# Softmax attention in a hybrid network: second pass by four heads, first pass by head pairs

## Chip, cores and metric

The kernel runs on one core of a Trainium2 chip. The metric is the device time of one execution in microseconds, the median of several runs; lower is better.

## The reference, cut to what matters

The network sends 8 sequences of 512 tokens and 128 features through eight residual blocks (a Mamba block in two directions, experts, linear attention, experts, retention, a transformer block with experts, a latent attention, the transformer block again). Three of them hold softmax attention with 16 heads of 8 features:

```python
# transformer block (L1_ffn), twice
scores = jnp.einsum('bhqd,bhkd->bhqk', q, k) / jnp.sqrt(jnp.float32(HD))
attn_w = jax.nn.softmax(scores, axis=-1)
ctx = jnp.einsum('bhqk,bhkd->bhqd', attn_w, v)
...
# latent attention (L1_attn_b), once, causal
scores = jnp.einsum('bhqd,bhkd->bhqk', q, k) * scale
causal = jnp.triu(jnp.ones((s, s), dtype=bool), k=1)
scores = jnp.where(causal[None, None], -jnp.inf, scores)
attn = jax.nn.softmax(scores, axis=-1)
out = jnp.einsum('bhqk,bhkd->bhqd', attn, v)
```

## The kernel before

Two sequences are in work at a time, one in each of two slots; each slot has its own working memory and four PSUM banks of 128 x 512 float32. A slot walks through a list of steps, and a static schedule, made from the estimated lengths in `LENGTH`, interleaves the sections of both slots' steps into one order that every engine follows; the slots are about half the network apart, so that one slot's attention meets the other's Mamba, expert or retention steps. The softmax is done in two passes. The first (`row_max`) computes the scores of one head by query tiles into four banks, and VectorE reduces each to its negated row maxima, which then become three extra rows of the stacked queries. The second (`attend`) computes the transposed scores of two heads into banks 0 and 1, ScalarE takes the exponential of both, and TensorE multiplies the probabilities by the values (a column of ones gives the sums) into bank 2 or 3, where every head has a group of 32 partitions; `kt` counts the four key tiles. The scores of a turn wait for the exponential of the turn before it in the same slot.

Of the kernel before, what the change touches and what calls it, by code (L numbers as in the profile page):

```python
# [46 lines left out]
def layout(sections):  # L47
# [75 lines left out]
    "row_max": {"bank0": 1, "bank1": 1, "bank2": 1, "bank3": 1},  # L123
    "max_rows": {"max_parts": 1, "max_out": 16, "max_stacked": 32, "bank0": 1},
    "attend_first": {"multiplied": 3, "bank1": 4},
    "attend": {"multiplied": 4, "bank1": 4},
    "attend_turn2": {"multiplied": 4, "gathered": 1, "bank1": 4, "bank2": 1},
    "attend_turn3": {"multiplied": 4, "gathered": 1, "bank1": 4, "bank3": 1},
# [13 lines left out]
    "ret_pair_first": 2, "ret_pair": 2, "ret_out": (2, 6, 13), "attn_in": 9, "lat_in": (6, 3, 6), "row_max": (1.2, 1.2), "max_rows": 6,  # L142
    "attend_first": (1.2, 1.8, 1.8, 1.8), "attend": (1.8, 1.8, 1.8, 1.8), "attend_turn2": (1.8, 1.8, 1.8, 2.4), "attend_turn3": (1.8, 1.8, 1.8, 2.4), "attended": 5,
# [4 lines left out]
def schedule():  # L148

    mamba = [("norm", 0), ("mamba_in", 0)]  # L150
    for d in range(2):
        mamba += [("mamba_dir", d)] + [("scan_first" if n < 2 else "scan", (d, n)) for n in range(NS)] + [("mamba_out", d)]
    mamba += [("combine", 0)]
    steps = [("load", 0)] + mamba
    experts0 = [("norm", 0), ("moe0_in", 0)]
    experts0 += [("moe0" if e else "moe0_first", e) for e in range(E)] + [("moe0_out", 0)]
    linear = [("norm", 0), ("linear", 0), ("project", ("lin_Wo", "lin_bo", 1.0, "X"))]
    retention = [("norm", 0), ("ret_in", 0), ("stack", 0)]
    retention += [("ret_pair" if p else "ret_pair_first", p) for p in range(HP)]
    retention += [("ret_out", 0), ("project", ("ret_Wo", None, 0.5, "X"))]  # L160
    def attention(causal):
        part = [("stack", 0)] + [("row_max", (h, causal)) for h in range(H)] + [("max_rows", 0)]
        kinds = {0: "attend_first", 2: "attend_turn2", 4: "attend_turn3", 6: "attend_turn2"}
        part += [(kinds.get(a2, "attend"), (a2, causal)) for a2 in range(HP)]
        return part + [("attended", causal)]

    experts1 = [("norm", 0), ("attn_in", 0)] + attention(False) + [("project", ("f_Wo", "f_bo", 1.0, "W"))]
    experts1 += [("moe1_in", 0)] + [("moe1" if e else "moe1_first", e) for e in range(E)] + [("moe1_out", 0)]
    latent = [("norm", 0), ("lat_in", 0)] + attention(True) + [("project", ("lat_wo", "lat_bo", 1.0, "X"))]
    steps += experts0  # L170
    steps += linear
    steps += experts0
    steps += retention
    rest = len(steps)
    steps += experts1
    steps += latent
    steps += experts1
    steps.insert(rest, ("rest", 0))
    return steps + [("store", 0)]
# [113 lines left out]
def network(nc, x, wts, rows, consts, tables, out):  # L293
# [3 lines left out]
    with stack:  # L297
# [23 lines left out]
        maskb = sb("maskb", [P, 2, P], BF16)  # L321
        half_ident = sb("half_ident", [P, 2, P], BF16)
        half_mask = sb("half_mask", [P, 2, P], BF16)
        selb = sb("selb", [3 * 2 * NS, 2 * NS], BF16)
# [1009 lines left out]
        def row_max_t(c, s, arg):  # L1334
            h, causal = arg
            if h == 0:
                pe.wait_ge(c.sem("stacked"), c.past("stacked"))
            r = head_rows(h, NSTACK)
            for qt in range(NT):
                n = (qt + 1) * P if causal else T  # L1340
                pe.wait_ge(c.drained(qt), c.fill_before(qt))
                last = pe.matmul(bank(s, qt)[:, 0:n], stacks(s, QS)[r, h // 2, qt * P:(qt + 1) * P],  # L1342
                                 stacks(s, KS)[r, h // 2, 0:n], start=True, stop=not causal)
                if causal:
                    last = pe.matmul(bank(s, qt)[:, qt * P:n], identb[:, :], maskb[:, 0, :], start=False, stop=True)
                last.then_inc(c.fills(qt), 1)
                if qt == 1:
                    yield

        def row_max_v(c, s, arg):  # L1350
            h, causal = arg
            for qt in range(NT):
                n = (qt + 1) * P if causal else T
                v.wait_ge(c.filled(qt), c.fill(qt))
                v.tensor_reduce(minus_max(s)[:, qt, h:h + 1], bank(s, qt)[:, 0:n], AXX, ALU.max, negate=True).then_inc(c.drains(qt), 1)  # L1355
                if qt == 1:
                    yield

        def max_rows_v(c, s, arg):
            for b in range(4):  # L1360
                v.wait_ge(c.drained(b), c.fill_past(b))
            split3(c, minus_max(s), [max_parts(s)[:, :, k, :] for k in range(3)],
                          ar(s, NMR, NT * H).rearrange("p (t h) -> p t h", t=NT)).then_inc(c.raises("max_parts"), 1)
# [26 lines left out]
        pair_probs = lambda s, kt, n: halves(ar(s, PROBS + 2 * T * (kt % 2), 2 * T))[:, :, 0:n]  # L1390

        def attend_t(c, s, arg):

            a2, causal = arg
            if a2 == 0:
                pe.wait_ge(c.sem("max_stacked"), c.past("max_stacked"))
                pe.wait_ge(c.drained(0), c.fill_before(0))
            for kt in range(NT):
                q0 = query_tiles(causal, kt)
                pe.wait_ge(c.drained(1), c.fill_before(1, kt))  # L1400
                for par in range(2):
                    r = head_rows(par, NMAX)
                    last = pe.matmul(bank(s, par)[:, 0:T - q0], stacks(s, KS)[r, a2, kt * P:(kt + 1) * P],  # L1403
                                     stacks(s, QS)[r, a2, q0:T], start=True, stop=not causal)
                if causal:
                    for half in range(2):
                        n = 64 * (half + 1)
                        for par in range(2):
                            r = slice(64 * par, 64 * par + 64)
                            last = pe.matmul(bank(s, par)[:, 0:n], half_ident[r, half, :], half_mask[r, half, 0:n],  # L1410
                                             start=False, stop=half == 1)
                last.then_inc(c.fills(1), 1)
                if kt:
                    pair_values(c, s, a2, kt - 1, causal)
                elif a2:
                    pair_values(c, s, a2 - 1, NT - 1, causal)
                if kt == NT - 1 and a2 and a2 % 2 == 0:
                    turn_group(c, s, a2 // 2 - 1)
                if kt < NT - 1:
                    yield  # L1420

        def pair_values(c, s, a2, kt, causal):

            b = 2 + a2 // 2 % 2
            if a2 % 2 == 0 and kt == 0:
                pe.wait_ge(c.drained(b), c.fill_before(b))
            q0 = query_tiles(causal, kt)
            for par in range(2):
                at = 32 * (2 * (a2 % 2) + par)
                last = pe.matmul(bank(s, b)[at:at + HD + 1, q0:T], vaug(s)[:, kt, 2 * a2 + par, :],  # L1430
                                 pair_probs(s, kt, T - q0)[:, par, :], start=kt == 0, stop=kt == NT - 1,
# [27 lines left out]
        def attend_s(c, s, arg):  # L1459

            a2, causal = arg
            for kt in range(NT):
                n = T - query_tiles(causal, kt)
                a.wait_ge(c.filled(1), c.fill(1, kt))
                if a2 and kt == 0:
                    a.wait_ge(c.sem("multiplied"), c.past("multiplied"))
                elif a2:
                    a.wait_ge(c.sem("multiplied"), c.nth("multiplied", kt))
                elif kt >= 2:
                    a.wait_ge(c.sem("multiplied"), c.nth("multiplied", kt - 1))  # L1470
                a.activation(pair_probs(s, kt, n), both_banks(s, 0, n), ACT.Exp, scale=SCORE_SCALE).then_inc(c.drains(1), 1)  # L1471
                if kt == 1 and a2 and a2 % 2 == 0:
                    gather_s(c, s, a2 // 2 - 1)
                if kt < NT - 1:
                    yield

        def attend_v(c, s, arg):

            for _ in range(NT - 1):
                yield  # L1480
            divide_v(c, s, arg[0] // 2 - 1)

        def attended_t(c, s, causal):

            pe.wait_ge(c.drained(1), c.fill_past(1))
            pair_values(c, s, HP - 1, NT - 1, causal)
# [200 lines left out]
        attend = {kind: attend_t for kind in ("attend_first", "attend_turn2", "attend_turn3", "attend")}  # L1687
# [7 lines left out]
        WEIGHT_LOADS = (3 + 2 * 2 * 2) * 16  # L1695
# [15 lines left out]
        def _(sp):  # L1711
# [3 lines left out]
            for n, name in enumerate(("ident", "mask_k")):  # L1715
# [51 lines left out]
        def _(dve):  # L1767
# [11 lines left out]
            v.tensor_copy(maskb[:, 0, :], const("mask_q"))  # L1779
            v.tensor_copy(maskb[:, 1, :], const("mask_k"))  # L1780
            for half in range(2):
                v.tensor_copy(half_ident[:, half, :], half_stage(0, half))
                v.tensor_copy(half_mask[:, half, :], half_stage(1, half))
            dve.wait_ge(setup["A_exp"], 1)
# [185 lines left out]
```

## Time and profile before

| | |
|---|---|
| time, median of 3 runs | 7171.57 us (7169.78 to 7175.49) |
| profiled execution, its own time | 7179.2 us |
| span in the profile | 7177.4 us |
| granted TensorE clock, mean | 0.801 |
| PE matmul busy | 5241.3 us (73%) |
| DVE (VectorE) busy | 4036.7 us (56%) |
| ACT (ScalarE) busy | 2555.1 us (36%) |
| POOL (GpSimd) busy | 782.8 us (11%) |

PE is TensorE, PEld its weight loads. A float32 matmul leaves two records in the trace. The granted clock is a share of the full 2.4 GHz; 0.5 is the lower level of 1.2 GHz. Busy shares are averages over stages with different limits, so the chain of waits, followed back from the last instruction, says more of what ended last.

### The profile page before, as it was taken

The page shows a single profiled execution, that of the slowest core. Times are in us where ns is not written, and L with a number is a line of the kernel's source. Part 1 is how long each engine was busy: PE and PEld are TensorE (multiplying, and loading weights), DVE is VectorE, ACT ScalarE, POOL GpSimd, SP SyncE. Part 2 cuts the span into 40 slices and gives each one's busy share as a digit, 9 for nine tenths or more (in the row PEclk, how much of TensorE's full clock was granted, in tenths as well). Part 3 has the DMA queues.
Part 4 walks back from the last instruction along what each step waited for, and adds up shares of the span by engine and source line. Part 5 has one row for each costly group of instructions (what it writes and reads, how often), then busy time and mean ns, then how long its engine had stood idle before and what let it go on. Part 6 is the DMA issues. An engine that isn't in the chain of part 4 may idle for free.

```text
span 7177.4 us, 62225 instructions
## 1 busy us (share of the span) xinstructions
PE 5241.3 (73%) x22636; PEld 2393.2 (33%) x22636; DVE 4036.7 (56%) x8000; ACT 2555.1 (36%) x3394; POOL 782.8 (11%) x413
## 2 busy tenths in 40 slices
PE   4666777777876777777777678777787767777857
PEld 2232243333324233334232324323423423432423
DVE  5657665527654766635763576563666475654232
ACT  2322523354342442245224243324432435233413
POOL 2201200002100220001200021000220022000000
PEclk8776887788878787788788789768877868777968
DMA  1000001000001000100000000020000000010010
GB/s 70 0 17 16 0 17 30 15 4 17 14 1 32 2 1 17 30 14 4 17 14 17 17 1 17 2 43 4 6 12 14 17 17 1 17 30 15 2 30 2
DMA packets 54785, 106.79 MB, mean 15 GB/s; under 512 B 8128, under 2 KB 43712, under 8 KB 47936
## 3 DMA queue, kind: packets, MB, share of 16 engines
q1 hardware_dynamic: 54464, 102.66, 6.5%
q8 instruction: 184, 3.01, 0.2%
q14 instruction: 137, 1.12, 0.1%
HBM read 74.18 MB, written 28.44 MB: 14 GB/s over the span
## 4 chain that ended last, share of the span: by engine, by line
PE 45%; DVE 25%; issue 12%; ACT 11%; DMA 4%; POOL 3%; SPq 1%; DVEq 0%; POOLq 0%; ACTq 0%; PEldq 0%
PE bank L1430 6%; DVE arena L1355 5%; PE bank L1578 5%; PE bank L1342 5%; PE bank L1568 4%; ACT arena L1471 4%; PE bank L678 4%; PE bank L1403 3%; PE bank L913 3%; DVE arena L711 3%; PE bank L923 2%; DVE arena L706 1%; POOL arena L717 1%; ACT L1471 1%; DMA parts<-arena 1%
## 5 line engine op out<-in xcount | busy, mean ns | idle before, releaser
L1471 ACT ACTIVATE arena<-bank 128x1024 f32<-128x1024 f32 (+3 forms) x768 | 704.0, 917 | 729.4 <-PE bank L1403 471.9
L1355 DVE TENSOR_REDUCE arena<-bank 128x1 f32<-128x512 f32 (+3 forms) x1536 | 851.3, 618 | 187.0 <-PE bank L1342 121.6
L1342 PE MATMUL bank<-arena 48*128 48x512 bf16 (+3 forms) x1536 | 672.0, 503 | 272.2 <-DVE arena L1355 186.7
L717 POOL TENSOR_TENSOR arena<-arena 128x1024 f32<-128x1024 f32 x256 | 603.1, 2356 | 1682.6 <-DVE arena L711 1674.5
L1430 PE MATMUL bank<-arena 128*9 128x512 f32 (+3 forms) x3072 | 757.2, 573 | 8.4 <-ACT arena L1471 8.4
L711 DVE TENSOR_TENSOR_SCAN arena<-arena 128x1024 f32<-128x1024 f32 x256 | 687.8, 2687 | 58.4 <-ACT arena L691 50.9
L678 PE MATMUL bank<-arena,consts 128*128 128x512 f32 x1024 | 594.7, 712 | 71.7 <-POOL arena L717 71.6
L440 POOL TENSOR_TENSOR small<-small,mhalf 128x4 f32<-128x4 f32 x120 | 122.0, 1017 | 4665.2 <-DVE small L425 4664.5
L1568 PE MATMUL bank<-arena,weights 128*128 128x512 f32 x1024 | 525.7, 642 | 77.1 <-ACT arena L1587 77.0
L1403 PE MATMUL bank<-arena 51*128 51x512 bf16 (+2 forms) x1536 | 301.2, 381 | 305.4 <-ACT arena L1471 240.2
L1578 PEld LDWEIGHTS bank<-weights,arena 128*128 128x128 f32 x4096 | 484.0, 195 | 75.6 <-issue 73.8
L1578 PE MATMUL bank<-weights,arena 128*128 128x128 f32 x4096 | 494.9, 279 | 16.3 <-DVE arena L1599 16.3
L1599 DVE SCALAR_TENSOR_TENSOR arena<-bank,arena 128x128 f32<-128x128 f32 x512 | 143.8, 344 | 592.1 <-PE bank L1578 592.1
L1587 ACT ACTIVATE arena<-bank,weights 128x512 f32<-128x512 f32 x512 | 345.4, 686 | 348.2 <-PE bank L1568 342.4
L1342 PEld LDWEIGHTS bank<-arena 48*128 48x128 bf16 x1536 | 138.3, 102 | 761.7 <-DVE arena L1355 454.8
L706 DVE TENSOR_TENSOR arena<-arena,bank 128x1024 f32<-128x1024 f32 x256 | 309.3, 1208 | 113.1 <-PE bank L666 112.8
L691 ACT ACTIVATE arena<-arena,weights 128x511 f32<-128x511 f32 x512 | 340.7, 714 | 78.6 <-DVE arena L711 54.9
L1403 PEld LDWEIGHTS bank<-arena 51*128 51x128 bf16 x1536 | 76.0, 94 | 806.1 <-ACT arena L1471 619.3
L945 DVE SCALAR_TENSOR_TENSOR arena<-bank,weights,arena 128x512 f32<-128x512 f32 x256 | 190.1, 750 | 249.5 <-PE bank L913 232.6
L678 PEld LDWEIGHTS bank<-arena,consts 128*128 128x128 f32 x1024 | 212.7, 222 | 319.4 <-issue 193.4
L697 ACT COPY arena<-bank 128x512 f32<-128x512 f32 x256 | 148.1, 579 | 460.7 <-PE bank L666 416.7
L1568 PEld LDWEIGHTS bank<-arena,weights 128*128 128x128 f32 x1024 | 184.9, 200 | 362.3 <-ACT arena L1587 243.6
(287 smaller groups left out, 6681.3 us busy)
## 6 DMA issues: line engine op xcount, KB each, us to landing
parts<-arena SPq DMA_DIRECT2D x128, 192.0 KB, 3.1
arena<-parts SPq DMA_DIRECT2D x128, 192.0 KB
arena<-parts SPq DMA_DIRECT2D x128, 128.0 KB
weights<-in_wts SPq DMA_DIRECT2D x1, 9213.0 KB, 27.9
arena<-in_tables SPq DMA_DIRECT2D x32, 256.0 KB, 2.9
arena<-parts SPq DMA_DIRECT2D x128, 64.0 KB
X<-in_x SPq DMA_DIRECT2D x8, 256.0 KB, 3.1
out<-X SPq DMA_DIRECT2D x8, 256.0 KB, 2.3
```

The costliest lines, as they stand in the source:

```text
L678: last = pe.matmul(bank(s, 2 + h)[:, :], I, BX(s, n)[:, h, :], start=n == 0, stop=n == NS - 1)
L706: v.tensor_tensor(BX(s, n), halves(ar(s, DX, 1024)), bank(s, 0)[:, :].unsqueeze(1).to_broadcast([P, 2, T]), ALU.mult).then_inc(c.drains(0), 1)
L711: v.tensor_tensor_scan(flat, ar(s, RING + 1024 * (n % 2), 1024), flat, 0.0, ALU.mult, ALU.add).then_inc(c.raises("state"), 1)
L717: g.tensor_tensor(BX(s, n), BX(s, n), CB(s, n).unsqueeze(1).to_broadcast([P, 2, T]), ALU.mult).then_inc(c.raises("state_c"), 1)
L1342: last = pe.matmul(bank(s, qt)[:, 0:n], stacks(s, QS)[r, h // 2, qt * P:(qt + 1) * P], stacks(s, KS)[r, h // 2, 0:n], start=True, stop=not ...
L1355: v.tensor_reduce(minus_max(s)[:, qt, h:h + 1], bank(s, qt)[:, 0:n], AXX, ALU.max, negate=True).then_inc(c.drains(qt), 1)
L1403: last = pe.matmul(bank(s, par)[:, 0:T - q0], stacks(s, KS)[r, a2, kt * P:(kt + 1) * P], stacks(s, QS)[r, a2, q0:T], start=True, stop=not ...
L1430: last = pe.matmul(bank(s, b)[at:at + HD + 1, q0:T], vaug(s)[:, kt, 2 * a2 + par, :], pair_probs(s, kt, T - q0)[:, par, :], start=kt == 0, ...
L1471: a.activation(pair_probs(s, kt, n), both_banks(s, 0, n), ACT.Exp, scale=SCORE_SCALE).then_inc(c.drains(1), 1)
L1568: pe.matmul(bank(s, j % 2)[:, :], w("We1", e * H1 + j * P, P), ar(s, OT1, T), start=True, stop=True).then_inc(c.fills(j % 2), 1)
L1578: last = pe.matmul(bank(s, 2)[:, t * P:(t + 1) * P], h1(s, e, j)[:, t * P:(t + 1) * P], w("We2", (e * 4 + j) * P, P), start=j == 0, stop=j ...
L1587: a.activation(h1(s, e, j), bank(s, j % 2)[:, :], ACT.Gelu, bias=w("be1", e * 4 + j, 1)).then_inc(c.drains(j % 2), 1)
```

## The change

The first pass takes the two heads of a pair together: their scores go into two neighbouring banks, and one reduce reads both; two such pairs of banks take turns. The causal mask of the first pass is added by two halves of 64 rows, as in the second pass. The second pass takes four heads (`q`) in eight turns: for each key tile two head pairs (`two`), each with scores and exponential as before, and then the four heads' value matmuls of the key tile before, one behind the other in the four column groups. The probabilities of four heads need twice the room, and their second buffer is that of the queries. The step list, its counts and its lengths follow.

```diff
 LENGTH = {
-    ... "row_max": (1.2, 1.2), "max_rows": 6,
-    "attend_first": (1.2, 1.8, 1.8, 1.8), "attend": (1.8, 1.8, 1.8, 1.8), "attend_turn2": (1.8, 1.8, 1.8, 2.4), "attend_turn3": (1.8, 1.8, 1.8, 2.4), "attended": 5,
+    ... "row_max": (2.3, 2.3), "max_rows": 6,
+    "attend_first": 8 * (1.5,), "attend_turn2": 7 * (1.5,) + (2.1,), "attend_turn3": 7 * (1.5,) + (2.1,), "attended": 5,
...
         def row_max_t(c, s, arg):
...
             for qt in range(NT):
                 n = (qt + 1) * P if causal else T
-                pe.wait_ge(c.drained(qt), c.fill_before(qt))
-                last = pe.matmul(bank(s, qt)[:, 0:n], stacks(s, QS)[r, h // 2, qt * P:(qt + 1) * P],
-                                 stacks(s, KS)[r, h // 2, 0:n], start=True, stop=not causal)
+                k = qt % 2
+                pe.wait_ge(c.drained(2 * k + 1), c.fill_before(2 * k + 1, qt // 2))
+                for par in range(2):
+                    r = head_rows(par, NSTACK)
+                    last = pe.matmul(bank(s, 2 * k + par)[:, 0:n], stacks(s, QS)[r, a2, qt * P:(qt + 1) * P],
+                                     stacks(s, KS)[r, a2, 0:n], start=True, stop=not causal)
                 if causal:
-                    last = pe.matmul(bank(s, qt)[:, qt * P:n], identb[:, :], maskb[:, 0, :], start=False, stop=True)
-                last.then_inc(c.fills(qt), 1)
+                    for half in range(2):
+                        for par in range(2):
+                            r = slice(64 * par, 64 * par + 64)
+                            last = pe.matmul(bank(s, 2 * k + par)[:, qt * P + 64 * half:n], half_ident[r, half, :],
+                                             half_mask_q[r, half, 64 * half:P], start=False, stop=half == 1)
+                last.then_inc(c.fills(2 * k + 1), 1)
                 if qt == 1:
                     yield
 
         def row_max_v(c, s, arg):
...
-                v.tensor_reduce(minus_max(s)[:, qt, h:h + 1], bank(s, qt)[:, 0:n], AXX, ALU.max, negate=True).then_inc(c.drains(qt), 1)
+                v.tensor_reduce(minus_max(s)[:, qt, 2 * a2:2 * a2 + 2], both_banks(s, k, n), AXX, ALU.max,
+                                negate=True).then_inc(c.drains(2 * k + 1), 1)
...
-        pair_probs = lambda s, kt, n: halves(ar(s, PROBS + 2 * T * (kt % 2), 2 * T))[:, :, 0:n]
+        quad_probs = lambda s, kt, two, n: ar(s, (PROBS, QF)[kt % 2] + 2 * T * two, 2 * T).rearrange("p (b t) -> p b t", b=2)[:, :, 0:n]
 
         def attend_t(c, s, arg):
...
+                for two in range(2):
+                    a2 = 2 * q + two
+                    pe.wait_ge(c.drained(1), c.fill_before(1, 2 * kt + two))
+                    for par in range(2):
+                        r = head_rows(par, NMAX)
+                        last = pe.matmul(bank(s, par)[:, 0:T - q0], stacks(s, KS)[r, a2, kt * P:(kt + 1) * P],
+                                         stacks(s, QS)[r, a2, q0:T], start=True, stop=not causal)
...
+                    last.then_inc(c.fills(1), 1)
+                    if two:
+                        if kt:
+                            quad_values(c, s, q, kt - 1, causal)
+                        elif q:
+                            quad_values(c, s, q - 1, NT - 1, causal)
+                        if kt == NT - 1 and q:
+                            turn_group(c, s, q - 1)
                     yield
 
-        def pair_values(c, s, a2, kt, causal):
+        def quad_values(c, s, q, kt, causal):
 
-            b = 2 + a2 // 2 % 2
-            if a2 % 2 == 0 and kt == 0:
+            b = 2 + q % 2
+            if kt == 0:
                 pe.wait_ge(c.drained(b), c.fill_before(b))
             q0 = query_tiles(causal, kt)
-            for par in range(2):
-                at = 32 * (2 * (a2 % 2) + par)
-                last = pe.matmul(bank(s, b)[at:at + HD + 1, q0:T], vaug(s)[:, kt, 2 * a2 + par, :],
-                                 pair_probs(s, kt, T - q0)[:, par, :], start=kt == 0, stop=kt == NT - 1,
+            for k in range(4):
+                last = pe.matmul(bank(s, b)[32 * k:32 * k + HD + 1, q0:T], vaug(s)[:, kt, 4 * q + k, :],
+                                 quad_probs(s, kt, k // 2, T - q0)[:, k % 2, :], start=kt == 0, stop=kt == NT - 1,
                                  skip_group_check=True)
             last.then_inc(c.raises("multiplied"), 1)
 
         def attend_s(c, s, arg):
...
+                for two in range(2):
+                    a.wait_ge(c.filled(1), c.fill(1, 2 * kt + two))
+                    if two == 0:
+                        if q and kt == 0:
+                            a.wait_ge(c.sem("multiplied"), c.past("multiplied"))
+                        elif q:
+                            a.wait_ge(c.sem("multiplied"), c.nth("multiplied", kt))
+                        elif kt >= 2:
+                            a.wait_ge(c.sem("multiplied"), c.nth("multiplied", kt - 1))
+                    a.activation(quad_probs(s, kt, two, n), both_banks(s, 0, n), ACT.Exp, scale=SCORE_SCALE).then_inc(c.drains(1), 1)
+                    if kt == 1 and two == 0 and q:
+                        gather_s(c, s, q - 1)
                     yield
```

## Rows read from the trace of the kernel before

**Rows 1.** Groups by line and form: shapes, count; busy us, mean ns; idle before, releaser.
```profile
L1355 DVE TENSOR_REDUCE arena<-bank 128x1 f32<-128x512 f32 x1152 | 714.1, 686 | 132.3 <-PE bank L1342 121.6 <-PE bank L1345 9.3
L1430 PE MATMUL bank<-arena 128*9 128x512 f32 x2304 | 638.5, 635 | 0.8 <-ACT arena L1471 0.8
...
L1355 DVE TENSOR_REDUCE arena<-bank 128x1 f32<-128x384 f32 x128 | 70.3, 550 | 27.2 <-PE bank L1345 27.0
```

**Rows 2.** Timeline, last second pass: start us, length us, what [idle before <-releaser].
```profile
7038.69 1.63 PE L1430 MATMUL bank<-arena 128*9 128x512 f32 x4
...
7040.25 0.39 PE L1403 MATMUL bank<-arena 51*128 51x512 bf16 x2
...
7040.57 1.03 PE L1430 MATMUL bank<-arena 128*9 128x512 f32 x4
7040.68 1.02 ACT L1471 ACTIVATE arena<-bank 128x1024 f32<-128x1024 f32 x1 [0.86 <-PE bank L1403]
```

**Rows 3.** The page's chain that ended last: share of the span by line.
```profile
PE bank L1430 6%; DVE arena L1355 5%; PE bank L1578 5%; PE bank L1342 5%; PE bank L1568 4%; ACT arena L1471 4%; PE bank L678 4%; PE bank L1403 3%; PE bank L913 3%; DVE arena L711 3%; PE bank L923 2%; DVE arena L706 1%; POOL arena L717 1%; ACT L1471 1%; DMA parts<-arena 1%
```

More of the change, by code:

```diff
@@ L122 @@
                "bank2": 1, "bank3": 1},
-    "row_max": {"bank0": 1, "bank1": 1, "bank2": 1, "bank3": 1},
+    "row_max": {"bank1": 2, "bank3": 2},
     "max_rows": {"max_parts": 1, "max_out": 16, "max_stacked": 32, "bank0": 1},
[L125 to L128, printed above, removed]
+    "attend_first": {"multiplied": 3, "bank1": 8},
+    "attend_turn2": {"multiplied": 4, "gathered": 1, "bank1": 8, "bank2": 1},
+    "attend_turn3": {"multiplied": 4, "gathered": 1, "bank1": 8, "bank3": 1},
     "attended": {"multiplied": 1, "gathered": 1, "context": 1, "bank3": 1},
@@ L141 @@
     "moe0_in": (19, 9, 6), "moe0_first": 4, "moe0": (2, 2), "moe0_out": (3.5, 7), "linear": (9, 4, 4), "project": (2, 3), "ret_in": (11, 6), "stack": (7, 7),
-    "ret_pair_first": 2, "ret_pair": 2, "ret_out": (2, 6, 13), "attn_in": 9, "lat_in": (6, 3, 6), "row_max": (1.2, 1.2), "max_rows": 6,
-    "attend_first": (1.2, 1.8, 1.8, 1.8), "attend": (1.8, 1.8, 1.8, 1.8), "attend_turn2": (1.8, 1.8, 1.8, 2.4), "attend_turn3": (1.8, 1.8, 1.8, 2.4), "attended": 5,
+    "ret_pair_first": 2, "ret_pair": 2, "ret_out": (2, 6, 13), "attn_in": 9, "lat_in": (6, 3, 6), "row_max": (2.3, 2.3), "max_rows": 6,
+    "attend_first": 8 * (1.5,), "attend_turn2": 7 * (1.5,) + (2.1,), "attend_turn3": 7 * (1.5,) + (2.1,), "attended": 5,
     "moe1_in": (6, 8, 1), "moe1_first": 4, "moe1": (3.5, 3.5), "moe1_out": (5, 8), "store": 2, "rest": 5,
@@ L161, in attention @@
     def attention(causal):
-        part = [("stack", 0)] + [("row_max", (h, causal)) for h in range(H)] + [("max_rows", 0)]
-        kinds = {0: "attend_first", 2: "attend_turn2", 4: "attend_turn3", 6: "attend_turn2"}
-        part += [(kinds.get(a2, "attend"), (a2, causal)) for a2 in range(HP)]
+        part = [("stack", 0)] + [("row_max", (a2, causal)) for a2 in range(HP)] + [("max_rows", 0)]
+        kinds = ("attend_first", "attend_turn2", "attend_turn3", "attend_turn2")
+        part += [(kinds[q], (q, causal)) for q in range(H // 4)]
         return part + [("attended", causal)]
@@ L320, in network @@
         identb = sb("identb", [P, P], BF16)
-        maskb = sb("maskb", [P, 2, P], BF16)
         half_ident = sb("half_ident", [P, 2, P], BF16)
         half_mask = sb("half_mask", [P, 2, P], BF16)
+        half_mask_q = sb("half_mask_q", [P, 2, P], BF16)
         selb = sb("selb", [3 * 2 * NS, 2 * NS], BF16)
@@ L1334, in row_max_t @@
         def row_max_t(c, s, arg):
-            h, causal = arg
-            if h == 0:
+            a2, causal = arg
+            if a2 == 0:
                 pe.wait_ge(c.sem("stacked"), c.past("stacked"))
-            r = head_rows(h, NSTACK)
+                for b in (0, 2):
+                    pe.wait_ge(c.drained(b), c.fill_before(b))
             for qt in range(NT):
                 n = (qt + 1) * P if causal else T
-                pe.wait_ge(c.drained(qt), c.fill_before(qt))
-                last = pe.matmul(bank(s, qt)[:, 0:n], stacks(s, QS)[r, h // 2, qt * P:(qt + 1) * P],
-                                 stacks(s, KS)[r, h // 2, 0:n], start=True, stop=not causal)
-                if causal:
-                    last = pe.matmul(bank(s, qt)[:, qt * P:n], identb[:, :], maskb[:, 0, :], start=False, stop=True)
-                last.then_inc(c.fills(qt), 1)
+                k = qt % 2
[4 more added lines that the diff above has]
+                                     stacks(s, KS)[r, a2, 0:n], start=True, stop=not causal)
+                if causal:
+                    for half in range(2):
[4 more added lines that the diff above has]
+                last.then_inc(c.fills(2 * k + 1), 1)
                 if qt == 1:
@@ L1350, in row_max_v @@
         def row_max_v(c, s, arg):
-            h, causal = arg
+            a2, causal = arg
             for qt in range(NT):
                 n = (qt + 1) * P if causal else T
-                v.wait_ge(c.filled(qt), c.fill(qt))
-                v.tensor_reduce(minus_max(s)[:, qt, h:h + 1], bank(s, qt)[:, 0:n], AXX, ALU.max, negate=True).then_inc(c.drains(qt), 1)
+                k = qt % 2
+                v.wait_ge(c.filled(2 * k + 1), c.fill(2 * k + 1, qt // 2))
+                v.tensor_reduce(minus_max(s)[:, qt, 2 * a2:2 * a2 + 2], both_banks(s, k, n), AXX, ALU.max,
+                                negate=True).then_inc(c.drains(2 * k + 1), 1)
                 if qt == 1:
@@ L1359, in max_rows_v @@
         def max_rows_v(c, s, arg):
-            for b in range(4):
+            for b in (1, 3):
                 v.wait_ge(c.drained(b), c.fill_past(b))
@@ L1389, in network @@
         gathered = lambda s, g: ar(s, TMP + T * (g % 2), T)[0:GROUP_ROWS, :]
-        pair_probs = lambda s, kt, n: halves(ar(s, PROBS + 2 * T * (kt % 2), 2 * T))[:, :, 0:n]
+        quad_probs = lambda s, kt, two, n: ar(s, (PROBS, QF)[kt % 2] + 2 * T * two, 2 * T).rearrange("p (b t) -> p b t", b=2)[:, :, 0:n]
         def attend_t(c, s, arg):
-            a2, causal = arg
-            if a2 == 0:
+            q, causal = arg
+            if q == 0:
                 pe.wait_ge(c.sem("max_stacked"), c.past("max_stacked"))
@@ L1399, in attend_t @@
                 q0 = query_tiles(causal, kt)
-                pe.wait_ge(c.drained(1), c.fill_before(1, kt))
-                for par in range(2):
[L1402 to L1419, printed above, removed]
+                for two in range(2):
[5 more added lines that the diff above has]
+                                         stacks(s, QS)[r, a2, q0:T], start=True, stop=not causal)
+                    if causal:
+                        for half in range(2):
+                            n = 64 * (half + 1)
+                            for par in range(2):
+                                r = slice(64 * par, 64 * par + 64)
+                                last = pe.matmul(bank(s, par)[:, 0:n], half_ident[r, half, :], half_mask[r, half, 0:n],
+                                                 start=False, stop=half == 1)
+                    last.then_inc(c.fills(1), 1)
[6 more added lines that the diff above has]
+                            turn_group(c, s, q - 1)
@@ L1420, in attend_t @@
                     yield
-        def pair_values(c, s, a2, kt, causal):
-            b = 2 + a2 // 2 % 2
-            if a2 % 2 == 0 and kt == 0:
+        def quad_values(c, s, q, kt, causal):
+            b = 2 + q % 2
+            if kt == 0:
                 pe.wait_ge(c.drained(b), c.fill_before(b))
             q0 = query_tiles(causal, kt)
-            for par in range(2):
-                at = 32 * (2 * (a2 % 2) + par)
-                last = pe.matmul(bank(s, b)[at:at + HD + 1, q0:T], vaug(s)[:, kt, 2 * a2 + par, :],
-                                 pair_probs(s, kt, T - q0)[:, par, :], start=kt == 0, stop=kt == NT - 1,
+            for k in range(4):
+                last = pe.matmul(bank(s, b)[32 * k:32 * k + HD + 1, q0:T], vaug(s)[:, kt, 4 * q + k, :],
+                                 quad_probs(s, kt, k // 2, T - q0)[:, k % 2, :], start=kt == 0, stop=kt == NT - 1,
@@ L1459, in attend_s @@
         def attend_s(c, s, arg):
-            a2, causal = arg
+            q, causal = arg
             for kt in range(NT):
                 n = T - query_tiles(causal, kt)
[L1464 to L1474, printed above, removed]
+                for two in range(2):
[10 more added lines that the diff above has]
+                        gather_s(c, s, q - 1)
                     yield
         def attend_v(c, s, arg):
-            for _ in range(NT - 1):
+            for _ in range(2 * NT - 1):
                 yield
-            divide_v(c, s, arg[0] // 2 - 1)
+            divide_v(c, s, arg[0] - 1)
         def attended_t(c, s, causal):
             pe.wait_ge(c.drained(1), c.fill_past(1))
-            pair_values(c, s, HP - 1, NT - 1, causal)
+            quad_values(c, s, H // 4 - 1, NT - 1, causal)
             turn_group(c, s, H // 4 - 1)
@@ L1686, in network @@
         SYNC = {"lat_in": lambda c, s, arg: tables_y(c, s, 2), "max_rows": max_rows_y, "stack": stack_y, "ret_in": lambda c, s, arg: tables_y(c, s, 0)}
-        attend = {kind: attend_t for kind in ("attend_first", "attend_turn2", "attend_turn3", "attend")}
+        attend = {kind: attend_t for kind in ("attend_first", "attend_turn2", "attend_turn3")}
         TENSOR.update(attend)
@@ L1694, in network @@
         PAIRS = x.shape[0]
-        WEIGHT_LOADS = (3 + 2 * 2 * 2) * 16
+        WEIGHT_LOADS = (3 + 3 * 2 * 2) * 16
         def half_stage(n, half):
@@ L1714, in _ @@
             sp.dma_start(Rt[:, :], rows.to_broadcast([P, R_WIDTH])).then_inc(setup["weights_loaded"], 16)
-            for n, name in enumerate(("ident", "mask_k")):
+            for n, name in enumerate(("ident", "mask_k", "mask_q")):
                 at = C_AT[name][0]
@@ L1778, in _ @@
             v.tensor_copy(sel8b[:, :], const("sel8")[0:3 * E, :])
-            v.tensor_copy(maskb[:, 0, :], const("mask_q"))
-            v.tensor_copy(maskb[:, 1, :], const("mask_k"))
             for half in range(2):
@@ L1783, in _ @@
                 v.tensor_copy(half_mask[:, half, :], half_stage(1, half))
+                v.tensor_copy(half_mask_q[:, half, :], half_stage(2, half))
             dve.wait_ge(setup["A_exp"], 1)
```

## The prediction

> No single engine bounds the stages that change. In the second pass a pair of heads goes scores, exponential, next scores through one pair of banks, and undisturbed one such turn takes 1.51 us: the scores 0.39 us, then the 1.02 us exponential, with the value matmuls (1.03 us) hidden beside it [rows 2]. When the other sequence has TensorE work, or the clock is at its lower level (1.63 us for the same four value records), the value matmuls end last; 6% of the chain of waits, about 430 us, is theirs, and 5% each, about 360 us, is the first pass's reduces and its matmuls [rows 3].
>
> The change moves no arithmetic away. It puts four heads' value matmuls where two were, so two turns share one block. Four records of one head pair, 635 ns each on average [rows 1], already overlap to 1.03 us; I estimate 1.3 us for four heads in place of 2.06 us, 37% less, or 160 us of the 430 us. Half of that I give back, because the exponential chain of 1.51 us a turn then ends last: 80 us stay.
>
> In the first pass two reduces become one over 1024 columns. From 550 ns at 384 and 686 ns at 512 columns [rows 1], 1.06 ns a column, one of 1024 should take about 1.23 us instead of 1.37 us: 10% of 360 us, 36 us. Its matmuls of two heads on different rows should overlap as the scores do, but the reduce mostly ends last there, so I count 20 us. Together about 136 us: 7172 - 136 = 7035 us.
>
> The strongest way to the other side: with less to do TensorE drops to its lower clock more often; four heads' values at about 1.9 us then outlast the exponential and cost some 0.6 us a turn, and an eighth of the 768 turns would be 58 us, which with the first pass's gain lost gives about 7230 us. The interleaving of the two sequences also shifts, either way.
>
> I predict 7035 us, range 6940 to 7160 us; faster by over 0.2%: 0.76, within 0.2%: 0.08, slower: 0.16.

## The result and the profile after

The change is faster, but by about a quarter of what was forecast.

| | before | after |
|---|---|---|
| median of 15 runs each | 7184.43 us (7169.78 to 7205.33) | 7146.49 us (7131.75 to 7164.98) |
| ratio, 95% interval | 1 | 0.995 (0.9941 to 0.9959) |
| span of the profiled execution | 7177.4 us | 7152.4 us |
| granted TensorE clock, mean | 0.801 | 0.754 |
| PE matmul busy | 5241.3 us | 4830.0 us |
| DVE busy | 4036.7 us | 3999.8 us |
| ACT busy | 2555.1 us | 2515.1 us |

TensorE is busy for 411 us less and the span is 25 us shorter. The groups by line and form of the kernel after that answer to [rows 1], with the scores of the second pass (L1416) added; columns as there:

```profile
L1365 DVE TENSOR_REDUCE arena<-bank 128x2 f32<-128x1024 f32 x576 | 667.2, 1215 | 97.4 <-PE bank L1346 91.5 <-remote 5.4
L1442 PE MATMUL bank<-arena 128*9 128x512 f32 x2304 | 439.2, 846 | 0.0
L1416 PE MATMUL bank<-arena 51*128 51x512 bf16 x1152 | 288.1, 493 | 404.0 <-ACT arena L1485 319.5 <-DMA arena<-maxima 76.4
L1365 DVE TENSOR_REDUCE arena<-bank 128x2 f32<-128x768 f32 x64 | 60.6, 946 | 7.7 <-PE bank L1352 7.2
```

Two reduces of 686 ns became one of 1215 ns. The value matmuls (L1442) are as many as before and busy for 200 us less, because four heads overlap; yet one record takes 846 ns where it took 635 ns. The scores, whose shape and count have not changed, take 493 ns each; before, their group read:

```profile
L1403 PE MATMUL bank<-arena 51*128 51x512 bf16 x1152 | 244.7, 411 | 228.7 <-ACT arena L1471 164.1 <-DMA arena<-maxima 64.5
```

An unchanged matmul that gets longer points at the clock. In the last second pass of the run the other slot has no work, so it shows the change by itself. Busy time of each engine in that stretch, before and then after (the fields: stretch, length, busy us of PE, PEld, DVE, ACT and POOL with counts, granted clock, DMA share, GB/s):

```profile
core 0: us, PE busy (x) PEld busy (x) DVE busy (x) ACT busy (x) POOL busy (x), PEclk, DMA share, GB/s
7032.40:7084.50 52.10, 47.04 (x202) 7.55 (x202) 1.65 (x6) 34.17 (x36) 0.00 (x0) 0.93 0.00 1
```

```profile
6992.00:7059.60 67.60, 48.33 (x202) 7.16 (x202) 1.65 (x6) 34.22 (x36) 0.00 (x0) 0.53 0.00 0
```

The same 202 matmul records and the same 34 us of exponentials take 67.6 us in place of 52.1 us, and the granted clock is 0.53 in place of 0.93. The timeline of two turns there after the change answers to [rows 2]:

```profile
7000.65 0.61 PE L1416 MATMUL bank<-arena 51*128 51x512 bf16 x2 [1.12 <-ACT arena L1485]
...
7001.19 1.89 PE L1442 MATMUL bank<-arena 128*9 128x512 f32 x8
7001.30 1.02 ACT L1485 ACTIVATE arena<-bank 128x1024 f32<-128x1024 f32 x1 [0.71 <-PE bank L1416]
...
7003.02 0.61 PE L1416 MATMUL bank<-arena 51*128 51x512 bf16 x2
7003.66 1.02 ACT L1485 ACTIVATE arena<-bank 128x1024 f32<-128x1024 f32 x1 [1.34 <-PE bank L1416]
...
7004.74 0.61 PE L1416 MATMUL bank<-arena 51*128 51x512 bf16 x2 [1.12 <-ACT arena L1485]
```

Two turns take 7004.74 - 7000.65 = 4.09 us; before, at the full clock, they took 2 x 1.51 = 3.02 us. The eight value records of four heads (1.89 us) now outlast the exponential (1.02 us), and the next scores wait for them. In the turn without values TensorE waits 1.12 us for the exponential; before, a pair's values filled every turn and the wait in that timeline was 0.16 us:

```profile
7041.76 0.39 PE L1403 MATMUL bank<-arena 51*128 51x512 bf16 x2 [0.16 <-ACT arena L1471]
```

The pass before the change began at the lower clock too. Its first turns and two windows of it, one ahead of the rise of the clock and one behind it:

```profile
7033.44 0.61 PE L1403 MATMUL bank<-arena 51*128 51x512 bf16 x2 [1.12 <-ACT arena L1471]
...
7033.98 1.88 PE L1430 MATMUL bank<-arena 128*9 128x512 f32 x4
...
7035.79 0.61 PE L1403 MATMUL bank<-arena 51*128 51x512 bf16 x2
...
7038.15 0.61 PE L1403 MATMUL bank<-arena 51*128 51x512 bf16 x2
```

```profile
7036.00:7038.70 2.70, 2.70 (x10) 0.23 (x9) 0.00 (x0) 1.02 (x1) 0.00 (x0) 0.50 0.00 0
7040.30:7084.50 44.20, 40.18 (x186) 6.84 (x184) 1.65 (x6) 30.11 (x32) 0.00 (x0) 1.00 0.00 1
```

At the lower clock two turns took 7038.15 - 7033.44 = 4.71 us before, against 4.09 us now, so at that level the new second pass is the shorter one. But in the old one, once it had values to multiply, TensorE did not wait at all at the lower clock (2.70 us busy of 2.70 us); 8 us after the start of the pass the clock was at 1.00, and it stayed there. In the new one TensorE waited 1.12 us 17 times in the 32 turns, and the clock was 0.53 over the pass. So the time is lost because the level stays low.

The other slot's work differs from stage to stage, but the clock is lower in each of the 24 second passes. Over the 24 second passes (each from its first exponential to the start of the copy of its last group, the windows' clocks weighted by length) it goes from 0.93 to 0.72, and their lengths add up to 2058 us before and 1959 us after; the 24 first passes go from 1546 to 1410 us. These stretches hold work of both slots, so the sums don't add up to the span.

The page's chain that ended last, after, answers to [rows 3]:

```profile
DVE arena L1365 8%; PE bank L1442 5%; ACT arena L1485 5%; PE bank L1591 5%; PE bank L1581 4%; PE bank L1416 4%; PE bank L912 3%; DVE arena L710 3%; PE bank L677 3%; PE bank L922 2%; POOL arena L716 2%; DVE arena L705 2%; POOL small L439 1%; DVE small L419 1%; PE bank L445 1%
```

The value matmuls still hold 5% of the chain (6% before), though they are 200 us less busy; the reduces went from 5% to 8%, and the first pass's matmuls, 5% before, are no longer among its lines.

### The profile page after: what moved, and what is told of

Read it like the earlier page. It is cut to its first block, busy times and chain, and to the rows that moved or that the text cites. A ratio compares the mean times of both kernels' runs of the same rounds, so it can differ in the third digit from the quotient of the medians.

```text
span 7152.4 us, 62053 instructions
## 1 busy us (share of the span) xinstructions
PE 4830.0 (68%) x23148; PEld 2347.8 (33%) x23148; DVE 3999.8 (56%) x7232; ACT 2515.1 (35%) x3359; POOL 780.1 (11%) x413
## 4 chain that ended last, share of the span: by engine, by line
PE 40%; DVE 29%; issue 12%; ACT 11%; POOL 4%; DMA 3%; SPq 1%; DVEq 0%; another core or an unknown queue 0%; POOLq 0%; ACTq 0%; PEldq 0%
DVE arena L1365 8%; PE bank L1442 5%; ACT arena L1485 5%; PE bank L1591 5%; PE bank L1581 4%; PE bank L1416 4%; PE bank L912 3%; DVE arena L710 3%; PE bank L677 3%; PE bank L922 2%; POOL arena L716 2%; DVE arena L705 2%; POOL small L439 1%; DVE small L419 1%; PE bank L445 1%
## 5 line engine op out<-in xcount | busy, mean ns | idle before, releaser
L1365 DVE TENSOR_REDUCE arena<-bank 128x2 f32<-128x1024 f32 (+3 forms) x768 | 787.5, 1081 | 145.8 <-PE bank L1346 91.5
L710 DVE TENSOR_TENSOR_SCAN arena<-arena 128x1024 f32<-128x1024 f32 x256 | 708.7, 2769 | 60.8 <-ACT arena L690 53.8
L1416 PE MATMUL bank<-arena 51*128 51x512 bf16 (+3 forms) x1536 | 357.1, 459 | 491.8 <-ACT arena L1485 406.8
L1346 PE MATMUL bank<-arena 48*128 48x512 bf16 (+3 forms) x1536 | 346.8, 467 | 493.1 <-DVE arena L1365 425.1
L1442 PE MATMUL bank<-arena 128*9 128x512 f32 (+3 forms) x3072 | 520.4, 761 | 2.2 <-ACT arena L1485 2.2
L1467 DVE RECIPROCAL arena<-bank 128x16 f32<-128x16 f32 x96 | 24.7, 257 | 737.7 <-PE bank L1451 737.7
L1416 PEld LDWEIGHTS bank<-arena 51*128 51x128 bf16 x1536 | 77.6, 97 | 957.9 <-ACT arena L1485 792.6
L912 PE MATMUL bank<-WT,weights 128*128 128x512 f32 x512 | 327.8, 774 | 10.5 <-DVE arena L944 10.5
L1346 PEld LDWEIGHTS bank<-arena 48*128 48x128 bf16 x1536 | 73.1, 99 | 776.0 <-DVE arena L1365 643.0
```

The lines of the kernel that those rows point to most:

```text
L710: v.tensor_tensor_scan(flat, ar(s, RING + 1024 * (n % 2), 1024), flat, 0.0, ALU.mult, ALU.add).then_inc(c.raises("state"), 1)
L912: pe.matmul(bank(s, 1 + j)[:, :], w("w1", e * H0 + j * P, P), WT[s][:, :], start=True, stop=True).then_inc(c.fills(1 + j), 1)
L1346: last = pe.matmul(bank(s, 2 * k + par)[:, 0:n], stacks(s, QS)[r, a2, qt * P:(qt + 1) * P], stacks(s, KS)[r, a2, 0:n], start=True, stop=no ...
L1365: v.tensor_reduce(minus_max(s)[:, qt, 2 * a2:2 * a2 + 2], both_banks(s, k, n), AXX, ALU.max, negate=True).then_inc(c.drains(2 * k + 1), 1)
L1442: last = pe.matmul(bank(s, b)[32 * k:32 * k + HD + 1, q0:T], vaug(s)[:, kt, 4 * q + k, :], quad_probs(s, kt, k // 2, T - q0)[:, k % 2, :], ...
```

## The experiments

Theory C (clock): with the value matmuls of two turns in one block, TensorE idles in the other turn, is granted the lower clock in the second pass, and loses there what the shorter work gives. Theory S (schedule): the shorter estimated lengths moved the other slot's work to worse places.

### The first pass alone

```diff
-    "row_max": (1.2, 1.2)
+    "row_max": (2.4, 2.4)
...
-                pe.wait_ge(c.drained(qt), c.fill_before(qt))
+                pe.wait_ge(c.drained(2 * k + 1), c.fill_before(2 * k + 1, qt // 2))
+                for par in range(2):
```

The rest of the first pass is as in the change, and the second pass as before.

> The first pass by head pairs alone; the second pass is the old one by two heads, and the estimated length of a first-pass section is 2.4, so that a head pair counts as much in the schedule as two heads did and the order of the two slots against each other stays that of the kernel before. Theory C (clock: the second pass by four heads leaves TensorE idle more, is granted the lower clock and loses there what its shorter TensorE work gives): the first pass carries the whole gain, the 24 first passes shrink in sum by some 100 us or more (with the change they went from 1546 to 1410 us), the clock in the second passes stays over 0.9, and the kernel takes 7050 to 7120 us, ratio 0.982 to 0.991, better than the change. Theory S (schedule: the shorter estimated lengths moved the other slot's work to worse places): the same first pass, 0.985 or so, but then the full change with the old lengths must be better still. Theory F (the first pass gives little where another engine ends last): 0.995 to 1.000.

Measured: 7106.73 us, ratio 0.9897 (0.9876 to 0.9919). The first passes add up to 1378 us, the clock of the second passes is 0.90 on average (0.84 to 0.97 in the single ones), and the lone last one takes what it took before:

```profile
6970.30:7022.00 51.70, 46.45 (x202) 7.52 (x202) 1.65 (x6) 34.17 (x35) 0.00 (x0) 0.94 0.00 1
```

The time lies in theory C's range; theory F falls. So the first pass gives 1.0%, twice the whole change. The second pass by four heads costs 0.5% on top of it (0.995 / 0.9897 = 1.005).

### The change with the old lengths

```diff
-    "row_max": (2.3, 2.3)
+    "row_max": (2.4, 2.4)
-    "attend_first": 8 * (1.5,), "attend_turn2": 7 * (1.5,) + (2.1,), "attend_turn3": 7 * (1.5,) + (2.1,)
+    "attend_first": (1.2,) + 7 * (1.8,), "attend_turn2": 7 * (1.8,) + (2.4,), "attend_turn3": 7 * (1.8,) + (2.4,)
```

> The whole change, but with estimated lengths that add up to the old ones, stage by stage (2.4 for a section of the first pass, 1.8 for one of the second, 2.4 for a last one), so that the two slots stand against each other in the schedule as before. Theory S: the lost gain comes back, 7020 to 7080 us, ratio 0.978 to 0.987. Theory C: the lengths matter little, 7120 to 7170 us, ratio 0.992 to 0.998, no better than the first pass alone, and the clock of the second passes is still at 0.5 to 0.85; the lone last second pass still takes some 67 us at 0.53.

Measured: 7134.9 us, ratio 0.9941 (0.9923 to 0.996); the change has 0.995 (0.9941 to 0.9959). The old lengths bring nothing back, so theory S falls as an explanation of the loss. The clock of the second passes is 0.79 on average (0.50 to 0.91 in the single ones); the lone one is as with the change:

```profile
6972.60:7040.30 67.70, 48.44 (x202) 7.18 (x202) 1.65 (x6) 34.20 (x36) 0.00 (x0) 0.53 0.00 1
```

With these lengths the steps stand in the order that they had with the first pass alone, so the two runs show the second pass by itself: the first passes are the same (1382 and 1378 us), the 24 second passes add up to 2159 us against 2114 us, and the kernel is 0.4% slower (0.9941 / 0.9897 = 1.004).

### The change with zero values in the empty turns

```diff
+                    if two == 0:
+                        keep_busy(c, s, q, kt, causal)
...
+        def keep_busy(c, s, q, kt, causal):
+            g = q - 1 if q and kt == 0 else q
+            b = 2 + g % 2
+            if g == q:
+                pe.wait_ge(c.drained(b), c.fill_before(b))
+            q0 = query_tiles(causal, kt)
+            for k in range(2):
+                pe.matmul(bank(s, b)[32 * k:32 * k + HD + 1, q0:T], zeros[:, :], const("decay", q0, T - q0),
+                          start=g == q and kt <= 1, stop=False, skip_group_check=True)
```

The stationary is all zeros, the moving operand a table of constants.

> The change, and in each turn that has no value matmuls TensorE also multiplies two heads' columns by a stationary of zeros and adds that to the value bank, four records of the same form as a pair's values before; the sums stay what they are. TensorE thus gets back the work per two turns that it had before. Theory C: the lone last second pass, 67.5 us at a granted clock of 0.53 with the change and 52.1 us at 0.93 before, goes back to 51 to 55 us at over 0.9; the second passes beside other work are granted over 0.85 instead of 0.65 to 0.86; the kernel gets faster than the change though it does more: 7080 to 7135 us, ratio 0.987 to 0.993. Theory S: added work on the most occupied engine can only cost, 768 turns by up to 0.5 us on half of them, 7150 to 7250 us; the lone pass stays at 67 us or gets longer.

Measured: 6969.76 us, ratio 0.9709 (0.9683 to 0.9735), better than theory C's own range: 2.4% faster than the change (0.9709 / 0.995 = 0.976), with 1536 matmul records more. The lone last second pass:

```profile
6831.60:6884.20 52.60, 47.81 (x266) 7.66 (x262) 1.65 (x6) 34.15 (x35) 0.00 (x0) 0.91 0.00 1
```

64 records more, 15 us less, clock 0.91. It too began at the lower clock; TensorE waited 1.12 us once, in its third turn, and the clock was high 10 us after its start. Its timeline, where L1445 is the zero values and L1455 the four heads' values:

```profile
6841.47 0.39 PE L1417 MATMUL bank<-arena 51*128 51x512 bf16 x2
...
6841.78 1.05 PE L1455 MATMUL bank<-arena 128*9 128x512 f32 x8
6841.90 1.02 ACT L1498 ACTIVATE arena<-bank 128x1024 f32<-128x1024 f32 x1 [0.49 <-PE bank L1417]
...
6842.98 0.39 PE L1417 MATMUL bank<-arena 51*128 51x512 bf16 x2
...
6843.30 1.03 PE L1445 MATMUL bank<-consts,zeros 128*9 128x512 f32 x4
```

A turn is 1.51 us again (6842.98 - 6841.47), and at the full clock four heads take 1.05 us where two take 1.03 us. The schedule is that of the change, so its stretches can be set side by side. A second pass beside other work, with the change and then with the zero values:

```profile
3150.30:3229.40 79.10, 60.25 (x302) 20.26 (x302) 20.27 (x69) 44.92 (x49) 3.02 (x3) 0.74 0.02 7
```

```profile
3102.80:3173.80 71.00, 61.83 (x366) 19.92 (x362) 20.24 (x69) 44.86 (x49) 3.02 (x3) 1.00 0.03 8
```

VectorE and ScalarE do the same there (20.2 and 44.9 us); the clock goes from 0.74 to 1.00 and the stretch from 79.1 to 71.0 us. Over all 24 second passes the clock is 0.91 on average (0.81 to 1.00 in the single ones), and the sum goes from 1959 to 1804 us, 155 us of the 175 us between the two spans (7152.4 and 6977.0 us); the first passes stay (1410 and 1407 us).

### The control: zero values where the clock holds already

```diff
                     pair_values(c, s, a2, kt - 1, causal)
+                    if kt % 2:
+                        keep_busy(c, s, a2, kt, causal)
...
```

This is the first pass alone, with the same number of zero records in the old second pass. No turn is empty there, so they stand behind a pair's values.

> Control for the zero values: the first pass by head pairs with the old second pass by two heads (7106.7 us), and there too four zero records for every two turns, behind the values of each odd key tile. In this second pass the clock was at 0.90 already. Theory C: work in itself helps nothing where the clock needs no holding; the kernel gets slower than without them, 7115 to 7230 us, ratio 0.991 to 1.007, and the lone last second pass, 51.7 us, gets no shorter. Theory Z (the zeros help by something else than the clock, such as the order of TensorE's queue): faster than 7106.7 us here too, by some per cent.

Measured: 7242.58 us, ratio 1.0075 (1.0058 to 1.0092), 1.8% slower than without the zeros (1.0075 / 0.9897 = 1.018), a little more than theory C's range allowed. The lone second pass goes from 51.7 to 62.6 us at a clock that was high before too:

```profile
7090.80:7153.40 62.60, 59.11 (x266) 10.80 (x266) 1.65 (x6) 34.18 (x36) 0.00 (x0) 0.96 0.00 1
```

The 24 second passes were granted 0.94 on average, 0.90 without the zeros. The zeros in themselves cost; here they paid only where they took the clock from a low level to a high one. That speaks against theory Z, though the zeros stand at another place in the turn than in the run before.

### Zero values with the old lengths

The lengths of the second experiment in the kernel of the third.

> The change with the zero values (6969.8 us), but with estimated lengths that add up to the old ones, so that the two slots stand against each other in the schedule as before. It tells what made that kernel 1.9% faster than the first pass alone although TensorE does as much per two turns there. If it was the schedule with shorter second passes, usable once the clock holds, this one falls back to that of the first pass alone, 7060 to 7120 us, ratio 0.984 to 0.992. If the lengths matter as little as without the zeros (7134.9 against 7146.5 us), it stays at 6950 to 7000 us, ratio 0.968 to 0.975, and the four column groups themselves gave it. Under theory C the second passes are granted over 0.87 either way, against 0.79 without the zeros, and it is faster than the 7134.9 us by over 0.5%.

Measured: 7059.81 us, ratio 0.9822 (0.9805 to 0.9838), second passes at 0.91 on average. The time is at the lower end of the first range (7060 us), its ratio just under it, and far from the second: 0.8% better than the first pass alone in the same schedule (0.9822 / 0.9897 = 0.992), which is the second pass by four heads with the clock held, and 1.2% worse than with the short lengths (0.9709 / 0.9822 = 0.988), which is the lengths, the only thing that differs. Without the zeros the same two sets of lengths gave 0.9941 and 0.995.

## Why the prediction was right in direction and wrong in size

The forecast was 7035 us, 136 us less than 7172 us; measured were 7146.49 against 7184.43 us, 38 us less. The main cause: in the second pass by four heads TensorE is granted the lower clock. With the change alone the 24 second passes ran at 0.72 of the full clock on average, before at 0.93; when matmuls by zeros filled the turns that have no value matmuls and the clock went back to 0.91, the kernel took 6969.76 us, ratio 0.9709 in place of 0.995, though it did more. Holding the clock was worth 2.4%, and 1.2% where the estimated lengths added up to the old ones (0.9822 in place of 0.9941). Below, a turn is the scores and the exponential of one head pair for one key tile, and the lone passes are the last ones of the run, when the other slot has no work.

- **What bounds a turn was right.** The forecast said that undisturbed the exponential chain sets a turn, and that beside other work or at the lower clock the value matmuls end last. Undisturbed at the full clock the chain is scores, exponential, next scores, 1.51 us a turn before, and again 1.51 us with four heads when the clock was held. Since that chain did not change, the new second pass could only gain beside other work or at the lower clock, as forecast. One reading was off: the 1.63 us given for two heads' values at the lower clock come from a row during which the clock rose. Wholly at that level they took 1.88 us, and a turn 2.35 us.
- **The cost of four heads' values was estimated too high.** The estimate was 1.3 us in place of 2.06 us for two pairs; at the full clock the eight records took 1.05 us, two heads' four records 1.03 us. The Trainium skill, in the section "Measured speedup vs the span model" of "TensorE: Matmul & The Clock Gate", gives 2.38 times for three column tiles side by side; that four heads here cost what two did agrees in kind. At the lower clock it was the same, 1.89 us for the eight records and 1.88 us for the four.
- **The step that failed: that half of the 160 us saved on the values would stay as a gain of 80 us.** It took the durations at the full clock and left the granted clock of the new second pass as it was. With the first pass changed alone the kernel took 7106.73 us (ratio 0.9897); with the second pass too, the ratio was 0.995. The new second pass thus cost 0.5%, some 38 us, instead of saving 80 us; with estimated lengths that add up to the old ones it cost 0.4% (0.9941), and the 24 second passes added up to 2159 us, at a clock of 0.79, against 2114 us at 0.90 with the first pass changed alone. Every turn used to hold a pair's value matmuls, and TensorE was busy 47.04 of 52.1 us in the lone second pass at a clock of 0.93. With the values of two turns in one block it waits 1.12 us in every second turn, is busy 48.33 of 67.6 us, and the clock was 0.53. At one and the same level the new second pass loses nothing (two turns take 3.02 us before and, with the zeros, after at the full clock; 4.71 us before and 4.09 us after at the lower one). What it loses is the rise: the lone first pass leaves the clock at 0.50 in either kernel; before, TensorE then had turns without any wait, and the clock was at 1.00 after 8 us; after the change it stayed low for nearly the whole pass.
- **The way to the other side was named, with the right mechanism and too small a reach.** Against itself the forecast said that TensorE, with less to do, would fall to the lower clock, that four heads' values at about 1.9 us would outlast the exponential, and that this costs some 0.6 us a turn. Measured were 1.89 us and (4.09 - 3.02) / 2 = 0.53 us a turn. This was given an eighth of the 768 turns; the clock was lower in each of the 24 second passes than in the one of the same number before, and as low as 0.50.
- **The first pass gave more than the 56 us forecast.** Alone, in the old order of the slots, it gave 1.03% of 7175.14 us, 74 us. The reduce over 1024 columns was forecast at 1.23 us and took 1.215 us. But two old reduces in a row took 1.20 us and not 1.37 us, because their records overlap (38.36 us for 64 of them in the lone first pass without a mask), and the new one took 1.13 us there (36.28 us for 32), so the saving was 5% and not 10%. Underrated were the first pass's matmuls, counted at 20 us, and most of all in the causal first pass: the lone one went from 38.6 to 27.3 us, where VectorE was busy for 29.96 us of it before and TensorE for 37.89 us. There the matmuls and the mask ended last, not the reduces; the lone first pass without a mask, where VectorE does bind, went only from 38.4 to 36.3 us. With the first pass changed alone the 8 causal first passes went from 516 to 442 us in sum, the 16 others from 1030 to 936 us; how much of the latter is the matmuls beside the other slot's work, no run separates. The two lone first passes before and then after, each time the causal one first (fields: stretch, length, busy us of PE, PEld, DVE, ACT, POOL with counts, granted clock, DMA share, GB/s):

```profile
6858.70:6897.30 38.60, 37.89 (x126) 12.94 (x125) 29.96 (x64) 0.00 (x0) 0.00 (x0) 0.50 0.00 0
6985.20:7023.60 38.40, 36.65 (x63) 6.21 (x61) 38.36 (x64) 0.00 (x0) 0.00 (x0) 0.50 0.00 1
```

```profile
6815.50:6842.80 27.30, 17.45 (x186) 8.43 (x182) 24.88 (x32) 0.00 (x0) 0.00 (x0) 0.50 0.01 1
6947.10:6983.40 36.30, 18.64 (x62) 3.12 (x60) 36.28 (x32) 0.00 (x0) 0.00 (x0) 0.50 0.00 0
```

- **The schedule was left open, and it was not the reason.** With estimated lengths that add up to the old ones the change took 7134.9 us, ratio 0.9941 (0.9923 to 0.996), against 0.995 (0.9941 to 0.9959). The shorter lengths are worth something only when the clock holds: with the zero-valued matmuls in the turns without values they made 0.9709 out of 0.9822.
- **It was the clock and not the added work as such.** The same number of zero-valued matmuls, added to the kernel with the first pass changed alone, behind the values of the old second pass, whose clock was 0.90 without them, made that kernel 1.8% slower (7242.58 against 7106.73 us, ratios 1.0075 and 0.9897).

## What to carry to other kernels

Work taken off TensorE in a chain that another engine paces can be paid back in clock: before a change that batches matmuls and leaves turns without any, cost the turn at both levels of the granted clock, and ask at which level the stage before leaves it. If an unchanged matmul gets longer in the trace (here the scores, 411 to 493 ns), look at the granted clock of that stage before looking for contention. Filling the empty turns with matmuls that change nothing was worth 2.4% here (1.2% with the old estimated lengths); such matmuls cost 1.8% where no turn was empty and the clock was high already.

## What was not expected of the hardware

Waits of TensorE of 1.12 us, one in two turns, went with a granted clock of 0.53 over a whole second pass, while busy turns with waits of 0.16 us went with 0.93. Both passes began at 0.50. The Trainium skill, in Part 1 of "TensorE: Matmul & The Clock Gate", ties the lower clock to stretches in which the array idles and states a rule against idle gaps; the direction agrees. No wait of TensorE's matmuls in that lone pass was longer than 1.12 us, and TensorE was busy for 48.33 of its 67.6 us.

Matmuls of nine columns by a stationary of zeros held the clock as real values did: 0.91 in the lone second pass, against 0.93 before the change. And four column groups took 1.05 us where two took 1.03 us at the full clock, and 1.89 us where two took 1.88 us at the lower one.
